# Correlation products of 128 channels, written as pairs of 64-channel products in the two column halves of the array

## The chip, the cores and the metric

One core of one Trainium2 chip runs the whole program. The metric is the device time of one execution in microseconds; before the change it is 454.35 us (median of 3 runs, 454.26 to 454.91). The core's engines each follow their own instruction queue and meet at semaphores: TensorE (PE, with its weight loads listed apart as PEld), VectorE (DVE), ScalarE (ACT), GpSimd (POOL) and SyncE (SP), which issues most of the transfers.

## What is computed

The layer is a cross attention by autocorrelation followed by a mixture of experts. There are 32 sequences of 64 tokens with 512 channels, in 8 heads of 64 channels. The part that the change touches is this one:

```python
qf = jnp.fft.fft(q, axis=2)
kf = jnp.fft.fft(k, axis=2)
corr = jnp.fft.ifft(qf * jnp.conj(kf), axis=2).real      # per channel, over 64 lags
topk = int(C * np.log(L))                                 # 8
w, idx = jax.lax.top_k(corr.transpose(0, 1, 3, 2), topk)
w = jax.nn.softmax(w, axis=-1)
for i in range(topk):
    g = jnp.minimum(idx[:, :, None, :, i] + pos, L - 1)
    out = out + w[:, :, None, :, i] * jnp.take_along_axis(v, g, axis=2)
```

So for each sequence and channel there are 64 correlation values, the 8 largest of them become weights, and the values are shifted and summed with these weights. After that come a layer norm, a shared feed-forward block and 16 experts of which every token uses 2.

## The kernel before

The attention part runs in rounds, one per pair of sequences (128 tokens): `run(iteration)` calls each engine's `iteration` for n from -2 to 18, and the order of work on every engine is the order written there by hand. The Fourier transforms are matrix products. A round is a software pipeline: in round n TensorE makes the correlation of pair n, transposes the lag weights of pair n-1, transforms the context and the tokens of pair n+1, and turns the output of pair n-2.

In round n the order on TensorE is, by line:

- L584, the correlation: for 4 blocks of 128 channels and 2 sequences, `products_in` (96 spectral rows by 128 channels) is the stationary operand, the constant `corr` (96 rows by 64 lags) is streamed, and the result is 128 channels by 64 lags in `ps_corr`. These are 8 float32 products. In the trace each float32 product is two weight loads and two matmuls (called passes here), so 16 of each per round and 256 in all. It waits for the products of VectorE (L1046), which stand last in VectorE's round before.
- L597, four transposes of the lag weights, then (in every fourth round) small router products L609 or L616.
- L548, the context transform (two row halves of the array side by side), L556 with the lag weights, L645, L646, L536, L564 (the transform of the tokens, again two row halves), L666 (two products with 64 output channels, in the two column halves), L668, and L674 (four transposes).

VectorE in a round: L1053 and L1027 (residual and statistics of pair n-2), L1038 (the maxima, in two halves that wait for the two halves of L584), L1067 (the low part of the transposed lag weights, behind ScalarE's L870, which is behind L597), L1027, L1076, L1081, L1092 (marking the 8 largest), L1101, and the products L1046 that the next L584 needs. GpSimd's L1350 makes the lag weights that L597 transposes, and its L1354 the low part of the context that L548 needs. ScalarE's L874 and L875 copy what L548 made, ahead of the exponentials L881.

After the rounds come routing, a scatter of rows by GpSimd (L1381), the shared block and the experts (L536 again), all on TensorE in an order written out by hand.

Of the kernel before, what the change touches and what calls it, by code (L numbers as in the profile page):

```python
# [35 lines left out]
P = 128  # L36
SEQS, L, D = 32, 64, 512
# [23 lines left out]
EVEN = 96  # L61
HALF = 64
# [85 lines left out]
def build(nc, x, ctx, consts, gate, w_experts, sh_gu, sh_down, out):  # L148
    with ExitStack() as stack:
# [16 lines left out]
        def wait(eng, s, value):  # L166

            if not (isinstance(value, int) and value <= 0):
                eng.wait_ge(s, value)
# [12 lines left out]
        at, C = 0, {}  # L182
# [27 lines left out]
        def cut():  # L210
            b_at[0] += 1
            return arena[:, (b_at[0] - 1) * D:b_at[0] * D]
# [12 lines left out]
        products_in = [cut(), cut()]  # L225
# [104 lines left out]
        ps_in, ps_w, ps_corr = (ps_in0, ps_in1), (ps_w0, ps_w1), (ps_corr0, ps_corr1)  # L330
# [95 lines left out]
        def live(n, d):  # L426

            return n is None or 0 <= n + d < PAIRS
# [100 lines left out]
        def _(pe):  # L529
            mm = nc.tensor.matmul  # L530
# [41 lines left out]
            def iteration(h, b, n):  # L572
# [5 lines left out]
                if live(n, 0):  # L578
                    pe.wait_ge(products_ready, n + 1)
                    wait(pe, masked, 2 * n)  # L580
                    for c in range(KB):
                        for s in range(2):
                            at = c % 2 * P + s * L
                            last = mm(ps_corr[c // 2][:, at:at + L], products_in[s][0:EVEN, c * P:(c + 1) * P], C["corr"][0:EVEN, :],  # L584
                                      start=True, stop=True)
                        if c % 2:
                            last.then_inc(corr_psum, 1)
                if n == PAIRS:
                    shared_half(0, 0, 0, range(2, KB))
                if live(n, -1):  # L590
# [4 lines left out]
                    for c in range(KB):  # L595
                        cols = slice(c * P, (c + 1) * P)
                        last = nc.tensor.transpose(ps_T[:, cols], lagw[:, cols], C["identity"])  # L597
# [6 lines left out]
                if parts_at(n):  # L604
                    pe.wait_ge(x2T_ready, n - 2)
                    pe.wait_ge(resid_ready, n - 1)
                    for c in range(KB):
                        rows = slice(c * GW, (c + 1) * GW)
                        last = mm(ps_out[rows, :].rearrange("p (t n) -> p t n", t=GT), gate_sb[:, rows], shared_tokens((n - 3) // GT, c),  # L609
                                  start=True, stop=True, skip_group_check=True)  # L610
                    last.then_inc(logits_psum, 1)
                if sums_at(n):
                    pe.wait_ge(logits_ready, router_steps(n - 1))
                    pe.wait_ge(resid_ready, n - 1)
                    for t in range(GT):
                        last = mm(ps_out[:, t * E:(t + 1) * E], router_parts[:, t * P:(t + 1) * P], C["router"], start=True, stop=True)  # L616
                    if not single_at(n):
                        last.then_inc(logits_psum, 1)
                if single_at(n):
# [3 lines left out]
                    for c in range(KB):  # L623
                        last = mm(ps_out[:, GT * E:(GT + 1) * E], turned[:, c * P:(c + 1) * P], gate_sb[:, c * GW:c * GW + E],
                                  start=c == 0, stop=c == KB - 1)
# [43 lines left out]
                if live(n, -2):  # L669
                    pe.wait_ge(x2n_ready, n - 1)  # L670
                    wait(pe, lagwT_lo_ready, min(n, PAIRS))
                    for c in range(KB):
                        cols = slice(c * P, (c + 1) * P)
                        last = nc.tensor.transpose(ps_T[:, cols], x2n[n % 2][:, cols], C["identity"])  # L674
                    last.then_inc(x2T_psum, 1)

            def shared_tokens(g, c, where=x2T):

                cols = where[:, bass.ds(g * GT * D, GT * D)]
                return cols.rearrange("p (t c n) -> p c t n", t=GT, c=KB)[:, c]  # L680
# [53 lines left out]
            pe.wait_ge(matrices_lo_ready, 1)  # L734

            run(iteration)

            shared_half(0, 1, 0, range(3, KB))
# [30 lines left out]
            def weights_at(j):  # L769
                return pe.value_load(tile_at[0:1, j:j + 1], min_val=0, max_val=(RING - 1) * SLOT)  # L770
# [26 lines left out]
            at = [weights_at(0)]  # L797
# [641 lines left out]
```

## Time and profile before

| what | value |
|---|---|
| median of 3 runs | 454.35 us (454.26 to 454.91) |
| profiled execution, its own time | 453.6 us |
| span in its trace, first to last instruction | 451.8 us |
| around the span (453.6 - 451.8) | 1.8 us |
| mean granted TensorE clock | 0.989 of full |
| TensorE busy | 436.0 us (97%) |
| VectorE, ScalarE, GpSimd busy | 282.6, 230.4, 253.6 us |
| L584: matmuls, loads | 256 of 273 ns, 256 of 192 ns on average |

Busy time is the union of an engine's instructions, and the end of a matmul is modelled, so a TensorE that is busy all the time may still wait a little inside. The granted clock tells which stretches ran at half speed. A duration of one instruction is longer than its share of a stream, because instructions overlap: the spacing of starts is what counts for the time of a row of them.

### The profile page before, as it was taken

To read this page: it belongs to the slowest core of one execution; us is meant where nothing else is said; L and a number is where in the kernel's file an instruction comes from. 1 tells how busy PE (TensorE), PEld (TensorE's weight loads), DVE (VectorE), ACT (ScalarE), POOL (GpSimd) and SP (SyncE) were. 2 spreads that over 40 slices of the span, in tenths; PEclk is the share of its full clock that TensorE was granted. 3 is DMA by queue.
4 is the path that set the end of the run, shared out by engine and by line. 5 is a ranking of instruction groups with operands and counts; after the bars stand their busy time and mean duration, and the time that the engine had idled before them with its cause. 6 is when DMAs were issued, how large, how long until landed. Compare 5 with 4: busy or idle time off the path is not lost.

```text
span 451.8 us, 8726 instructions
## 1 busy us (share of the span) xinstructions
PE 436.0 (97%) x2412; PEld 320.8 (71%) x2412; DVE 282.6 (63%) x936; ACT 230.4 (51%) x551; POOL 253.6 (56%) x328
## 2 busy tenths in 40 slices
PE   7899999999999999889999999999999999999996
PEld 3555555665655564435888889999999999888885
DVE  3689998899899845287723364444444444139775
ACT  5457776666777625552123336665566656331220
POOL 3346666656566516606677349988877400067770
PEclk9989999999999969999999999999999999999999
DMA  6246655556653220023996579999998642258993
GB/s 229 93 124 235 203 176 177 185 171 225 194 181 121 106 81 38 33 94 139 334 364 239 188 295 309 308 325 311 314 331 304 207 161 107 91 149 262 298 302 120
DMA packets 41453, 91.75 MB, mean 203 GB/s; under 512 B 5056, under 2 KB 5184, under 8 KB 41408
## 3 DMA queue, kind: packets, MB, share of 16 engines
q1 hardware_dynamic: 33984, 61.84, 40.4%
q0 software_dynamic: 7424, 29.37, 19.6%
q8 instruction: 22, 0.36, 0.3%
q14 instruction: 23, 0.19, 0.2%
HBM read 49.77 MB, written 41.42 MB: 202 GB/s over the span
## 4 chain that ended last, share of the span: by engine, by line
PE 75%; POOL 7%; DVE 6%; issue 4%; DMA 3%; ACT 3%; DVEq 0%; SPq 0%; ACTq 0%; POOLq 0%
PE bank L536 38%; PE bank L584 6%; POOL x_slots L1381 6%; PE bank L766 4%; PE bank L668 4%; PE bank L548 3%; PE bank L564 3%; PE bank L556 3%; PE bank L666 3%; PE bank L645 2%; DMA x_slots<-spare,pos_i 2%; PE bank L597 2%; PE bank L689 2%; PE bank L674 1%; PE bank L788 1%
## 5 line engine op out<-in xcount | busy, mean ns | idle before, releaser
L536 PE MATMUL bank<-ring,xgT_hi 128*128 x376 | 69.4, 282 | 0.8 <-DVE xgT_lo L1163 0.8
L536 PEld LDWEIGHTS bank<-ring,xgT_hi 128*128 128x128 f32 x376 | 61.0, 189 | 4.9 <-issue 1.2
L536 PE MATMUL bank<-ring,xgT_lo 128*128 x188 | 53.0, 282 | 0.0
L1163 DVE TENSOR_TENSOR xgT_lo<-bank,xgT_hi 128x512 fp32r<-128x512 f32 x47 | 32.4, 691 | 32.2 <-ACT xgT_hi L944 30.6
L1408 POOL DMA_INDIRECT x2T<-y_rows,pos_i x16 | 16.5, 1033 | 43.7 <-DMA y_rows<-const_sb 39.1
L536 PE MATMUL bank<-tokens_hi,shgu_hi 128*128 128x512 f32 x96 | 37.4, 390 | 0.0
L536 PE MATMUL bank<-tokens_hi,shgu_lo 128*128 128x512 f32 x96 | 37.4, 389 | 0.0
L536 PE MATMUL bank<-x2T_lo,shgu_hi 128*128 128x512 f32 x96 | 37.4, 389 | 0.0
L1253 DVE TENSOR_TENSOR act_both<-bank,silu_sb 128x128 f32<-128x128 f32 x47 | 13.7, 291 | 36.5 <-ACT silu_sb L949 36.5
L536 PEld LDWEIGHTS bank<-ring,xgT_lo 128*128 128x128 f32 x188 | 35.7, 190 | 0.0
L949 ACT ACTIVATE silu_sb<-bank 128x128 f32<-128x128 f32 x47 | 13.0, 278 | 43.3 <-PE bank L536 43.3
L584 PE MATMUL bank<-const_sb,arena 96*128 96x64 f32 x256 | 30.7, 273 | 3.7 <-DVE arena L1101 1.9
L584 PEld LDWEIGHTS bank<-const_sb,arena 96*128 96x128 f32 x256 | 29.8, 192 | 6.1 <-issue 5.0
L536 PE MATMUL bank<-ring,actT_hi 128*128 x94 | 33.6, 438 | 0.0
L939 ACT CAST act_hi<-sh_act 128x512 fp32r<-128x512 f32 x15 | 9.3, 620 | 46.1 <-DVE sh_act L1022 46.1
L944 ACT CAST xgT_hi<-bank 128x512 fp32r<-128x512 f32 x47 | 27.5, 587 | 7.4 <-PE bank L766 7.3
L689 PE MATMUL bank<-x2T,shgu_sb 128*128 128x512 f32 x64 | 30.8, 627 | 0.3 <-DVE sh_act L1022 0.3
L1345 POOL TENSOR_TENSOR arena<-arena 128x512 f32<-128x512 f32 x16 | 20.4, 1276 | 17.4 <-ACT arena L889 17.4
L1381 POOL DMA_INDIRECT x_slots<-shgu_sb,pos_i x24 | 24.9, 1036 | 7.3 <-issue 7.3
L881 ACT ACTIVATE arena<-bank,top_neg 128x64 f32<-128x64 f32 x128 | 28.1, 347 | 0.0
L1092 DVE MATCH_REPLACE8 bank<-top_v,bank 128x64 f32<-128x64 f32 x128 | 25.9, 222 | 0.3 <-issue 0.3
L1027 DVE BATCH_NORM_STATS2 stats<-resid 128x6 f32<-128x512 f32 x32 | 22.0, 689 | 5.8 <-DMA resid<-x 3.5
(181 smaller groups left out, 1137.2 us busy)
## 6 DMA issues: line engine op xcount, KB each, us to landing
x_slots<-x2T SPq DMA_DIRECT2D x47, 256.0 KB, 3.3
x2T<-x_slots SPq DMA_DIRECT2D x39, 256.0 KB, 4.5
x2T<-w_experts POOLq DMA_DIRECT2D x8, 768.0 KB, 6.8
spare<-w_experts POOLq DMA_DIRECT2D x8, 768.0 KB, 7.3
y_rows<-xg_sb SPq DMA_DIRECT2D x24, 256.0 KB, 4.2
y_rows<-const_sb SPq DMA_DIRECT2D x23, 256.0 KB, 3.4
resid<-x SPq DMA_DIRECT2D x16, 256.0 KB, 2.8
arena<-ctx SPq DMA_DIRECT2D x16, 256.0 KB, 3.0
```

The lines of the kernel that those rows point to most:

```text
L536: last = mm(ps, a[i], b[k], start=start and n == 0, stop=stop and n == len(terms) - 1)
L584: last = mm(ps_corr[c // 2][:, at:at + L], products_in[s][0:EVEN, c * P:(c + 1) * P], C["corr"][0:EVEN, :], start=True, stop=True)
L668: mm(ps_out[:, :], C["out_rest"], w_rest, start=False, stop=True, skip_group_check=True).then_inc(out_psum, 1)
L689: last = mm(ps[:, :].rearrange("p (t n) -> p t n", t=GT), shgu_sb[:, col:col + P], shared_tokens(g, c), start=c == 0, stop=c == KB - 1)
L766: last = nc.tensor.transpose(ps_xgT[j % 2][:, cols], xg[j % XG][:, cols], C["identity"])
L881: last = nc.scalar.activation(segs(expz)[:, s], lags_of(s // KB)[:, s % KB], ACT.Exp, bias=top_neg[:, s:s + 1], scale=1.0)
L944: copy(xgT_halves[j % 2][0], ps_xgT[j % 2][:, :]).then_inc(xgT_hi_ready, 1)
L1027: nc.vector.bn_stats(stats[which][:, :], src).then_inc(stats_done[which], 1)
L1092: last = nc.vector.match_replace(lags_of(k)[:, at], tops[:, s], lags_of(k)[:, at], TAKEN)
L1163: tt(dst, src, hi.bitcast(F32), ALU.subtract).then_inc(done, 1)
L1345: tt(w_rest, w_rest, ctx_rest[(n - 1) % 3], ALU.mult).then_inc(out_rest_ready, 1)
L1381: nc.gpsimd.indirect_dma_start(x_slots[:, :], bass.IndirectOffsetOnAxis(ap=pos_i[:, k * PAIRS + t:k * PAIRS + t + 1], axis=0), row_buffer( ...
```

## The change

Each of the 8 products of a round is written as two, one for each half of its 128 channels. The half decides which 64 columns of `products_in` are loaded and to which 64 partitions of `ps_corr` the result goes, and with that which column half of the array works. The streamed operand is the same for both. Everything that reads `ps_corr` finds the same values in the same place, and the semaphore `corr_psum` is still raised by the last product of a pair of blocks. `skip_group_check` only tells the builder that two groups share a bank.

```diff
                     for c in range(KB):
                         for s in range(2):
                             at = c % 2 * P + s * L
-                            last = mm(ps_corr[c // 2][:, at:at + L], products_in[s][0:EVEN, c * P:(c + 1) * P], C["corr"][0:EVEN, :],
-                                      start=True, stop=True)
+                            for channels in range(2):
+                                rows, first = slice(channels * HALF, (channels + 1) * HALF), c * P + channels * HALF
+                                last = mm(ps_corr[c // 2][rows, at:at + L], products_in[s][0:EVEN, first:first + HALF], C["corr"][0:EVEN, :],
+                                          start=True, stop=True, skip_group_check=True)
                         if c % 2:
                             last.then_inc(corr_psum, 1)
```

No instruction changes its place among the others; lines behind the edit have numbers two higher. On TensorE, at the end of round 0 and the start of round 1 (`const_sb` holds `corr`, `arena` holds `products_in`; a row gives the shape of the output and how many such products follow each other):

```order
 L564 MATMUL bank<-silu_sb,const_sb 96x512 x2
 L570 MATMUL bank<-x2T 128x512 x2
-L584 MATMUL bank<-const_sb,arena 128x64 x8
-L597 MATMUL bank<-const_sb,arena 128x128 x4
+L586 MATMUL bank<-const_sb,arena 64x64 x16
+L599 MATMUL bank<-const_sb,arena 128x128 x4
 L548 MATMUL bank<-xgT_hi 128x512 x2
 L548 MATMUL bank<-xgT_lo,xgT_hi 128x512 x2
```

Eight products of 128 by 64 became sixteen of 64 by 64, between the same neighbours. In the trace that will be 32 loads and 32 matmuls a round in place of 16 and 16.

## Rows read from the trace of the kernel before

**Rows 1.** Busy time in one round: PE, PEld, DVE, ACT, POOL, then clock.

```profile
59.36:68.80 9.44, 9.44 (x55) 5.38 (x54) 8.81 (x39) 6.92 (x18) 6.11 (x14) 1.00 0.61 191
```

**Rows 2.** Chain that ended last, that round: start, us, engine, line.

```profile
58.92 0.44 PE bank L674 x4
59.36 1.75 PE bank L584 x16
61.11 0.44 PE bank L597 x4
...
68.36 0.44 PE bank L674 x4
```

**Rows 3.** Loads by line and shape: count, busy us, mean ns of one.

```profile
L584 PEld LDWEIGHTS bank<-const_sb,arena 96*128 96x128 f32 x256 | 29.8, 192 | 6.1 <-issue 5.0 <-DVE arena L1046 1.1
L668 PEld LDWEIGHTS bank<-arena,const_sb 128*128 128x128 f32 x32 | 4.8, 188 | 14.0 <-POOL arena L1345 14.0
L666 PEld LDWEIGHTS bank<-arena,const_sb 128*64 128x64 f32 x64 | 3.3, 134 | 14.9 <-issue 14.9
L609 PEld LDWEIGHTS bank<-x2T,gate_sb 128*32 128x32 f32 x24 | 0.5, 108 | 0.5 <-issue 0.5
```

**Rows 4.** Timeline of the load engine around one L584: start, us.

```profile
68.54 1.86 PEld L584 LDWEIGHTS bank<-const_sb,arena 96*128 96x128 f32 x16
70.27 0.20 PEld L597 LDWEIGHTS bank<-const_sb,arena 128*128 128x128 f32 x1
```

**Rows 5.** Timeline: column halves (L666) and the full array (L668).

```profile
66.17 1.08 PE L666 MATMUL bank<-arena,const_sb 128*64 128x512 f32 x4
...
67.23 1.13 PE L668 MATMUL bank<-arena,const_sb 128*128 128x512 f32 x2
```

**Rows 6.** Timeline at the router product L609, in four column quarters.

```profile
70.72 0.27 PE L597 MATMUL bank<-const_sb,arena 128*128 128x128 f32 x1
...
70.92 0.16 PEld L609 LDWEIGHTS bank<-x2T,gate_sb 128*32 128x32 f32 x8 [0.17 <-issue]
...
71.37 0.61 PE L609 MATMUL bank<-x2T,gate_sb 128*32 128x512 f32 x4
71.91 0.50 PE L548 MATMUL bank<-xgT_hi 64*128 64x512 f32 x2
```

**Rows 7.** Timeline of VectorE where it waits in that round.

```profile
61.26 0.62 DVE L1038 MAX8 top_v<-bank 128x8 f32<-128x64 f32 x4 [0.16 <-PE bank L584]
62.21 0.69 DVE L1067 TENSOR_TENSOR shd_lo<-bank,shd_hi 128x512 fp32r<-128x512 f32 x1 [0.33 <-ACT shd_hi L870]
```

**Rows 8.** Timeline of ScalarE, where it waits in that round.

```profile
61.59 0.58 ACT L870 CAST shd_hi<-bank 128x512 fp32r<-128x512 f32 x1 [1.60 <-PE bank L597]
```

**Rows 9.** Chain of the first rounds.

```profile
11.52 1.97 PE bank L584 x16
...
20.16 1.97 PE bank L584 x16
...
22.87 1.60 PE bank L548 x6
...
30.80 2.00 PE bank L584 x16
```

**Rows 10.** Timeline of GpSimd in round 1.

```profile
21.27 1.27 POOL L1354 TENSOR_TENSOR xgT_lo<-arena,xgT_hi 128x512 fp32r<-128x512 f32 x1
```

**Rows 11.** Busy time in two stretches, columns as in rows 1.

```profile
22.10:25.60 3.50, 3.50 (x17) 2.20 (x15) 2.02 (x6) 1.69 (x4) 0.89 (x3) 0.51 0.56 143
162.00:168.90 6.90, 6.90 (x19) 3.52 (x19) 0.91 (x2) 1.53 (x8) 0.88 (x4) 0.51 0.00 0
```

**Rows 12.** Timeline of TensorE ahead of the first of these stretches.

```profile
20.16 1.97 PE L584 MATMUL bank<-const_sb,arena 96*128 96x64 f32 x16 [1.94 <-DVE arena L1101]
```

**Rows 13.** Chain behind the rounds: the same product L689 twice.

```profile
163.11 3.60 PE bank L689 x4
...
173.09 1.72 PE bank L689 x4
```

## Prediction

> **What bounds the kernel now.** I read the chain that ended last first, then the busy time of one round, then the waits. From round 3 to round 15 the chain is TensorE alone: L674, L584, L597, L548 and so on, each starting where the one before ended, with 1.75 us for the 16 passes of L584 and 9.44 us for the round [rows 2]. The busy time says the same: TensorE 9.44 of 9.44 us [rows 1]. So a microsecond taken from L584 is taken from the round, as long as nothing else needs the 9.44 us. The nearest other engine is VectorE, 8.81 us busy, with two waits of 0.16 and 0.33 us, both of them behind L584: the second maxima wait for its second half, and L1067 waits for ScalarE's L870, which waits for L597, which follows L584 [rows 7]. ScalarE and GpSimd have over 2.5 us free.
>
> **What a pass of L584 costs, and why.** The loads of one L584 are 16 in 1.86 us, of which the last one takes 0.19 by itself: (1.86 - 0.19) / 15 = 0.111 us from load to load [rows 3, 4]. What part of this is the load? Across shapes a load lasts 188 ns with 128 columns, 134 with 64 and 108 with 32, whatever else happens: (188 - 108) / 96 = 0.83 ns a column [rows 3]. So 128 columns take 0.107 us of the array and 64 take 0.053. The streamed side: L674's four transposes with 128 columns come every 0.44 / 4 = 0.11 us [rows 2], or 0.86 ns a column, so the 64 lags need about 0.054 us. Load and stream together would be 0.16; the spacing is 0.111. The loads thus run beside the matmuls, and L584 is bound by its loads, with 0.004 to spare. This is what the edit attacks: it halves the columns of each load, and leaves the streamed 64.
>
> **What the edit makes of it.** There are 32 passes of 0.053 (load) beside 0.054 (stream). With the same 0.004 on top I take 0.058 us a pass in one column half; the bounds are 0.054 (no bubble) and 0.066 (two bubbles and a little more, since neither side has slack any longer). All then hangs on whether the two halves work at the same time. Two places of this trace say so. L666 has two products in the two column halves, 4 passes of 512 columns, and takes 1.08 us; L668, one product on the full array and 2 passes of 512, takes 1.13 [rows 5]. The second half costs nothing. And L609 has four products in four column quarters: 8 loads of 0.108 us lie within 0.16 us, and the second four of its 8 matmuls end 1.06 us after the start (71.37 + 0.61 - 70.92) [rows 3, 6]. So 16 passes in each half, beside each other: 16 x 0.058 = 0.93 us. What neither place shows is a long stream of such pairs with only 64 columns each; that is the main doubt, and a rival below.
>
> **What it adds.** Changing how the array is divided has a price. Where L584 is followed by L597, both on the whole array, the load of L597 starts at once (70.27, in the middle of the last passes) [rows 4]. Where L597 is followed by L609, in column quarters, the last L597 matmul starts at 70.72, streams 0.11, and the first load of L609 comes at 70.92: 0.09 us of nothing [rows 6]. From L609 to L548 (row halves) it is the same: the last four matmuls start from 71.37 on, they stream 512 x 0.83 = 0.43, and L548 comes at 71.91, 0.11 later with the spread of the four starts in it. After such a break the first load is not hidden either. Now L584 gets both: L674 to the halves (0.09, and 0.05 for the first load) and the halves to L597 (0.09, and 0.11 for its first load).
>
> Sum for a regular round: 0.09 + 0.05 + 0.93 + 0.09 + 0.11 = 1.27 us in place of 1.75, so 0.48 less. By the bounds of a pass it is 0.35 to 0.54 less. The issue of 64 instructions in place of 32 I cost at nothing, because L609's eight loads were issued within 0.16 - 0.11 = 0.05 us [rows 6]; at that rate 32 take 0.2 us. If that cover is gone, it is the first rival.
>
> **Who is late next.** VectorE has to give back the same 0.48. Its 0.16 goes, since both halves of L586 end long before the maxima ask. Its 0.33 goes if L870 comes earlier, and L870 sat idle 1.60 us for L597 [rows 8], so it moves by the full 0.48. That makes 0.49 for VectorE: just enough. L874 and L875 follow TensorE's L548, so the exponentials and GpSimd's products behind them move along. I take 0.48, with VectorE as the cap: more than 0.49 a round is not to be had.
>
> **First rounds.** In rounds 0 and 2 TensorE waits for VectorE's products, so the break ahead of L584 costs nothing. Round 0: 1.97 [rows 9] becomes 0.05 + 0.93 + 0.09 = 1.07 (the break ahead of L548 was there before), 0.90 less. Round 2: 2.00 becomes 1.18, 0.82 less. In round 1 L548 needs GpSimd's L1354, which ends at 21.27 + 1.27 = 22.54 [rows 10], and it starts at 22.87 in the chain [rows 9]: 0.33 at most, and I take 0.3. Together 2.0.
>
> **Sum.** 13 x 0.48 + 2.0 = 8.2 us. The profiled execution took 453.6 (span 451.8 and 1.8 around it), so 445.4; the median of the runs lies 0.75 above that execution, which gives **446.2 us**. What stands behind the rounds is one chain through TensorE, GpSimd's scatter and the experts, with no clock of its own, so I let it move as a whole.
>
> **A rule that speaks against it.** The first doubt is whether a load in one half may run beside a matmul in the other, as both use the same 96 rows. The rows show loads beside matmuls on the same rows: 0.111 us from load to load against 0.16 for both in L584, and in L609 the second set of four loads has ended 0.16 us after the start, while the first set of matmuls streams 0.43 [rows 4, 6]. The Trainium skill, in "TensorE: Matmul & The Clock Gate", Part 3, The mechanism, states that a weight load overlaps a matmul in flight only when the row groups differ. By that rule the two halves, which share their row groups, would take turns, and the time would be that of the last rival; the trace disagrees with it at both places.
>
> **Rivals.**
> *The halves take turns in a long stream* (slower). L609 and L666 are short bursts. If the queue does not reach far enough ahead to keep both halves fed, 32 passes follow each other: 32 x 0.058 = 1.86, the stage 0.09 + 0.05 + 1.86 + 0.09 + 0.11 = 2.20, that is 0.45 more in 13 rounds and about 0.1 in the first: 454.35 + 6.0 = 460.4. It decides from (1.75 - 0.34) / 16 = 0.088 us for a pair of passes on: above that the edit loses. For it: no pair of 64 by 64 in this trace. Against it: both bursts overlap fully. Chance 0.08.
> *VectorE binds earlier.* If L1067 still waits for ScalarE, only 0.16 comes back: 13 x 0.16 + 2.0 = 4.1, 450.3. For it: VectorE is busy 8.81 of what would be 8.96. Against it: L870 waits for TensorE alone. Chance 0.07.
> *The clock.* Two stretches run at half speed (1.2 of 2.4 GHz), 3.5 and 6.9 us long [rows 11]. Ahead of the first TensorE had waited 1.94 us for VectorE [rows 12]; ahead of the second it was busy. L689 takes 3.60 us in the second and 1.72 outside it [rows 13]. A denser L584 with breaks around it may move such a stretch. One more of 3.5 us costs up to 1.7 (447.9), one more of 6.9 up to 3.4 (449.6); without the second it would be 442.8. Chance 0.14 that it matters by over 1 us.
> *Loads and matmuls take turns on the same rows.* Then every pass costs 0.053 + 0.054 = 0.107 and the halves do not overlap: 32 x 0.107 = 3.4, the stage 3.76, 2.0 more in each of 16 rounds: 454.35 + 32 = 486. Rows 4 and 6 speak against it. Chance 0.03.
>
> **Chances and range.** Forecast 0.64 (its own range 445.5 to 448, from a pass of 0.054 to 0.066 with VectorE's cap); clock 0.14, VectorE 0.07, turns 0.08, loads 0.03; the rest, 0.04, is an overlap that just pays for the breaks. A measurement of this kernel tells about 0.2% (0.9 us) from no change. Faster: 0.64 + 0.14 + 0.07 = 0.85; same 0.04; slower 0.11. The range takes in the forecast, VectorE's bound and most of the clock cases: 442.5 to 450.5; what is left out is both kinds of turns, no change, and some of the clock.
>
> **What would show it.** L586 has 512 loads of about 134 ns and 512 matmuls, and a round's 32 loads lie within about 1.0 us, with each pair of halves some 0.01 us apart and pairs 0.058 apart. The chain has about 1.1 us for L586 and a break before it and behind it. VectorE's wait for the second maxima is gone and that for L870 nearly so; regular rounds last 8.9 to 9.0 us. I am wrong if the loads of one round stretch over 1.4 us, if TensorE waits anew in the round (for VectorE's L1067 or GpSimd's L1354), or if a half-speed stretch comes or goes.

## The result and the profile after

The changed kernel takes 443.47 us (median of 4 runs, 441.31 to 444.17) where the kernel before took 454.63 beside it: 0.9761 of its time, 95% interval 0.9731 to 0.9791. It is faster by 2.4%. The forecast was 446.2, so its direction is confirmed and its size was 2.7 us short.

The profiled execution took 443.76 us with a span of 441.9 (before 453.6 and 451.8). First the chain of waits of the kernel after (start, us, engine, line), in the first rounds and in one regular round:

```profile
11.78 1.15 PE bank L586 x32
...
19.60 1.71 PE bank L586 x32
21.31 1.05 PE bank L599 x4
22.36 1.40 PE bank L548 x6
...
56.16 0.44 PE bank L676 x4
56.60 1.08 PE bank L586 x32
57.68 0.59 PE bank L599 x4
58.27 0.90 PE bank L548 x6
...
65.08 0.44 PE bank L676 x4
65.52 1.08 PE bank L586 x32
```

TensorE is still the whole chain. The stage fell from 1.75 us [rows 2] to 1.08, and L599 behind it rose from 0.44 to 0.59, because the break from the column halves to the whole array now stands in it. Together 2.19 became 1.67. The round, from one L586 to the next, lasts 65.52 - 56.60 = 8.92 us instead of 9.44. (Over the regular rounds it is 8.92 for 9.43.)

The passes, from the view of one line's instructions (count, least, median and most ns of one) and from the timeline of the load engine around one L586:

```profile
L586 PEld LDWEIGHTS bank<-const_sb,arena x512: 132/138/231, 11.7 to 151.7; 96*64 96x64 f32 x171
L586 PE MATMUL bank<-const_sb,arena x512: 221/222/316, 11.8 to 151.8; 96*64 96x64 f32 x171
```

```profile
64.92 0.36 PEld L676 LDWEIGHTS bank<-const_sb,arena 128*128 128x128 f32 x3 [0.29 <-issue]
65.45 1.01 PEld L586 LDWEIGHTS bank<-const_sb,arena 96*64 96x64 f32 x32 [0.17 <-issue]
66.53 0.31 PEld L599 LDWEIGHTS bank<-const_sb,arena 128*128 128x128 f32 x3
```

The 32 loads of a round lie within 1.01 us. The last one takes 0.14 by itself, so the 16 pairs come (1.01 - 0.14) / 15 = 0.058 us apart, twice the rate of the 16 loads before, 0.111 apart [rows 4]. Two loads of 0.138 us start in every 0.058: the halves do work beside each other. Ahead of L586 the load engine now stands idle for 0.17 us, "issue", where L584's loads followed L674's at once; that is the break.

VectorE and ScalarE in the same round (a bracket at the row's end would tell a wait):

```profile
58.26 0.59 DVE L1040 MAX8 top_v<-bank 128x8 f32<-128x64 f32 x4
58.92 0.69 DVE L1069 TENSOR_TENSOR shd_lo<-bank,shd_hi 128x512 fp32r<-128x512 f32 x1
```

```profile
58.30 0.59 ACT L872 CAST shd_hi<-bank 128x512 fp32r<-128x512 f32 x1 [1.08 <-PE bank L599]
```

No bracket is left of VectorE's two waits [rows 7]; ahead of L1069 some 0.07 us remain (58.26 + 0.59 = 58.85, and 58.92). ScalarE's idle time ahead of L872 fell from 1.60 [rows 8] to 1.08.

Last, the busy time of the regular round and of the later half-speed stretch (columns as in rows 1):

```profile
56.60:65.52 8.92, 8.92 (x71) 4.62 (x72) 8.69 (x39) 6.93 (x18) 6.12 (x14) 1.00 0.63 201
176.90:183.80 6.90, 6.90 (x16) 3.49 (x15) 3.27 (x43) 3.82 (x9) 3.62 (x3) 0.51 0.53 190
```

VectorE is busy 8.69 of 8.92 us. And the stretch of 6.9 us at 1.2 instead of 2.4 GHz, which before began at 162 us [rows 11], now begins at 177.

**Where the 9.84 us of the profiled pair are.** Read from the start of the first matmul of L584 (L586) in each round (the chain puts some of these starts up to 0.2 us later):

| part of the span | before | after | gain |
|---|---|---|---|
| start to round 0 | 11.52 | 11.78 | -0.26 |
| round 0 to round 3 | 28.81 | 26.91 | 1.90 |
| round 3 to round 15, 12 rounds | 118.32 | 112.15 | 6.17 |
| round 15 to the rank product (L743, now L745) | 37.92 | 35.43 | 2.49 |
| behind it | 255.2 | 255.6 | -0.4 |

The last row but one holds the thirteenth regular round, 0.51. The other 2.0 us come from no product of the edit, and the experiments go into them.

### The profile page after: what moved, and what is told of

The parts are those of the page before. It is cut to its first block, busy times and chain, and to the rows that moved or that the text cites. A ratio compares the mean times of both kernels' runs of the same rounds, so it can differ in the third digit from the quotient of the medians.

```text
span 441.9 us, 9238 instructions
## 1 busy us (share of the span) xinstructions
PE 428.1 (97%) x2668; PEld 309.5 (70%) x2668; DVE 281.0 (64%) x936; ACT 230.5 (52%) x551; POOL 254.8 (58%) x328
## 4 chain that ended last, share of the span: by engine, by line
PE 77%; POOL 8%; DVE 4%; issue 4%; ACT 3%; DMA 2%; DVEq 0%; ACTq 0%; POOLq 0%
PE bank L536 39%; POOL x_slots L1383 6%; PE bank L768 4%; PE bank L670 4%; PE bank L586 4%; PE bank L548 3%; PE bank L564 3%; PE bank L691 3%; PE bank L668 3%; PE bank L556 3%; PE bank L599 2%; PE bank L647 2%; DMA x_slots<-spare,pos_i 2%; PE bank L676 2%; PE bank L570 1%
## 5 line engine op out<-in xcount | busy, mean ns | idle before, releaser
L851 ACT ACTIVATE silu_sb<-bank 128x512 f32<-128x512 f32 x16 | 9.5, 596 | 30.7 <-PE bank L536 26.9
L536 PE MATMUL bank<-shd_hi,act_hi 128*128 128x512 f32 x64 | 25.4, 397 | 0.0
```

The costliest lines, as they stand in the source:

```text
L536: last = mm(ps, a[i], b[k], start=start and n == 0, stop=stop and n == len(terms) - 1)
```

## Experiments

Two theories stand at first. The one of the prediction: each half takes its passes 0.058 us apart beside the other, two breaks cost 0.09 us and a load each, and VectorE is the next bound. Its rivals: the halves profit only because they alternate pass by pass (the queue reaches only a little way ahead); or VectorE already binds and hides part of the gain. And for the 2.0 us: the half-speed stretch moves with the program, or it moves by chance.

The edits are shown against the changed kernel, unless the text says otherwise; `...` stands for lines left out.

### Does the order of the passes matter?

```diff
-                    for c in range(KB):
-                        for s in range(2):
-                            at = c % 2 * P + s * L
-                            for channels in range(2):
+                    for k in range(2):
+                        for channels in range(2):
+                            for c in range(2 * k, 2 * k + 2):
+                                for s in range(2):
+                                    at = c % 2 * P + s * L
...
```

The same products, but four of the lower half (8 passes), then four of the upper.

> Each round makes four lower halves one after the other and then four upper halves, in place of lower and upper in turn; nothing else changes. My theory is that the two halves run beside each other because neighbours in the program go to different halves. If the queue reaches only a few instructions ahead, eight passes of one half pass before the other half is fed, the spacing of passes stays 0.058 us but 32 follow each other: the stage grows from 1.08 to about 2.0 us, the regular round from 8.92 to about 9.8 us, and the time to about 457. Rival: the queue finds work for the free half however far it stands (16 instructions here): the stage stays near 1.1 us and the time within 1 us of the changed kernel's 443.5.

Measured: 448.57 us (446.92 to 451.22), 0.9861 of before [0.9807, 0.9915]. Its chain in a round:

```profile
59.07 1.47 PE bank L587 x32
60.54 0.58 PE bank L599 x4
...
68.38 1.47 PE bank L587 x32
```

1.47 us lies between the two extremes of 1.1 (any distance is bridged) and 2.0 (the halves take turns); neither holds. Two pieces of its timeline, cut off while the stage runs: the loads up to 59.27 and the matmuls up to 59.83.

```profile
59.00 0.37 PEld L587 LDWEIGHTS bank<-const_sb,arena 96*64 96x64 f32 x5 [0.17 <-issue]
```

```profile
59.00 1.02 PE L587 MATMUL bank<-const_sb,arena 96*64 96x64 f32 x20
```

The first five loads come singly, 0.058 us apart (5 in the first 0.27). But by 0.83 us 20 matmuls have started. In program order the first 16 are 8 of the lower half and then 8 of the upper, and at 0.058 each they alone need 15 x 0.058 = 0.87. So passes of one half start before passes of the other that precede them in the program. One matmul can be told apart in the trace: the one that raises `corr_psum` first is the 16th of the round in the program. Here it is the 19th to start, in each of the 16 rounds; in the changed kernel it is the 16th. The Trainium skill, in "TensorE: Matmul & The Clock Gate", Part 3, The mechanism, states that matmuls start and end strictly in program order; the count of this run speaks against it for column halves. The first load of the upper half stands beside the sixth of the lower (both at 59.29), and it is the same at the next two changes of half (59.57 and 59.86). So three passes overlap at each of the three changes, and 32 - 3 x 3 = 23 passes in turn need 23 x 0.058 = 1.33, with 0.14 of break and first load 1.47, as measured. TensorE's queue, I read from this, reaches about 3 passes past those that can't yet go.

A shorter run tests the reach: two products of one half (4 passes), then two of the other.

```diff
                     for c in range(KB):
-                        for s in range(2):
-                            at = c % 2 * P + s * L
-                            for channels in range(2):
+                        for channels in range(2):
+                            for s in range(2):
+                                at = c % 2 * P + s * L
...
```

> Two products of one half, then two of the other (four passes of one half in a row), between one (the change) and four (448.6 us, a stage of 1.47 us). In the run of four the second half's first load came after five of eight passes, so the queue seems to reach three passes ahead. Theory by that reach: the second half starts one pass late and then both are always fed, the stage is 1.10 to 1.20 us and the time 443 to 445. Rival: each change of half costs a fixed part, so that the stage lies half way, 1.25 to 1.30 us, and the time at 445 to 447.

Measured: 443.59 us (441.97 to 445.31), 0.9783 [0.973, 0.9835]; in the chain:

```profile
56.93 1.13 PE bank L586 x32
...
65.89 1.13 PE bank L586 x32
```

1.13 us against 1.08: runs of four passes are nearly bridged by a reach of about three, as that theory had it. The halves need not alternate pass by pass, only within the reach.

### What a pass costs and what the breaks cost

Column quarters instead of halves: the load of 32 columns is shorter still, and the streamed 64 lags stay.

```diff
-                            for channels in range(2):
-                                rows, first = slice(channels * HALF, (channels + 1) * HALF), c * P + channels * HALF
+                            for channels in range(4):
+                                rows, first = slice(channels * 32, (channels + 1) * 32), c * P + channels * 32
...
```

> Four column quarters of 32 channels in place of two halves. Theory: a pass costs the longer of its load and its stream plus 0.004 us; the load falls from 0.053 to 0.027 us, the stream of 64 lags stays 0.054, so the spacing in one quarter stays 0.058 us, the stage stays about 1.05 us, the time 443 to 444. Rival: loads still bind, then the spacing falls to about 0.031 us and the stage to about 0.65 us (the time may move less, if VectorE now binds the round). Second rival: 128 instructions a round are too many to issue, then the stage grows above 1.2 us and the time rises with it, 0.1 us a round giving 1.6 us.

Measured: 441.61 us (441.39 to 443.22), 0.9719 [0.967, 0.9767].

```profile
56.25 1.03 PE bank L586 x64
57.28 0.59 PE bank L599 x4
...
65.11 1.03 PE bank L586 x64
```

1.03 us against 1.08, and a round of 65.11 - 56.25 = 8.86. Half the columns again bring only 0.05: the 64 streamed lags bind now (in one quarter a load comes every 0.056 us, their stream needs 0.054), no longer the loads. The same kernel once more:

> The quarters once more, as the measure beside the run before it and against 0.9749 to 0.9761 of the halves. Theory: regular rounds of 8.87 us against 8.92, so 0.7 us less than the halves: 442 to 442.5, a ratio of 0.972 to 0.975. Rival: no difference that can be told.

It gave 441.73 us (441.35 to 442.29, 6 runs), 0.9737 [0.9708, 0.9765]: the same.

Next, two blocks of channels as before the change and two in halves. The breaks stay whole, and only half of the passes gain.

```diff
                     for c in range(KB):
+                        parts, width = (1, P) if c < 2 else (2, HALF)
...
-                            for channels in range(2):
+                            for channels in range(parts):
...
```

> Only the last two of the four channel blocks are split, the first two stay whole. This separates the breaks from the gain of a pass. Theory: 8 whole passes of 0.111 us, then 8 pairs of 0.058, and the breaks and unhidden loads stand in full (0.14 between whole and halves, 0.20 behind): 0.89 + 0.14 + 0.47 + 0.20 = 1.70 us in place of 1.75, so the regular round is 9.35 to 9.45 us and the time 452.5 to 454.5. Rival: the breaks are nearly free and the gain follows the split part, half of 0.51 us a round: regular rounds of 9.18 us, time near 449.

Measured: 451.07 us (448.54 to 452.16, 8 runs), 0.9925 [0.9896, 0.9954].

```profile
60.36 1.46 PE bank L587 x24
61.82 0.59 PE bank L600 x4
...
69.66 1.46 PE bank L587 x24
```

The stage with its second break is 1.46 + (0.59 - 0.44) = 1.61 us, 0.14 less than 1.75, and the round 9.30 is 0.13 less: a quarter of the whole edit's 0.51 for half of the products. A fixed price of the breaks explains it: half of the 1.75 - 0.93 = 0.82 that the passes give is 0.41, less 0.15 at each end, 0.11. The expectation had the stage at 1.70 and the round at 9.35 to 9.45, its rival (breaks nearly free) at 9.18: the breaks are a price, but a smaller one. Of the 0.09 in the stage, 0.05 is the break behind L586, which the expectation took as dear as the forecast did.

### Was VectorE the cap?

One reduction more on VectorE in each round, into a tile that nobody reads, ahead of the sums of the exponentials:

```diff
+                    nc.vector.reduce_sum(top_s2[:, :], segs(top_e[:, :]), axis=AX.X)
                     nc.vector.reduce_sum(top_s[:, :], segs(top_e[:, :]), axis=AX.X).then_inc(top_sum_ready, 1)
...
```

> The changed kernel with one VectorE instruction more in each round: the sum of the 8 exponentials (0.21 us in the timeline, about 0.13 from start to start) done twice, once into a tile that nobody reads. Theory: VectorE has no wait left in the regular round of 8.92 us, so it binds together with TensorE and the round grows by the whole instruction: 9.04 to 9.10 us, the time by 2 to 3 us to 445 to 446. Rival: TensorE alone binds and VectorE has slack that does not show as a wait: the round stays at 8.92 to 8.95, the time within 1 us of 443.

Measured: 443.21 us (441.81 to 444.47), 0.9791 [0.9748, 0.9833]. VectorE's timeline and the busy time of a round:

```profile
63.06 0.21 DVE L1099 TENSOR_REDUCE top_s<-top_e 128x8 f32<-128x64 f32 x1
63.18 0.21 DVE L1100 TENSOR_REDUCE top_s<-top_e 128x8 f32<-128x64 f32 x1
```

```profile
56.59:65.50 8.91, 8.91 (x70) 4.61 (x72) 8.77 (x40) 6.93 (x18) 6.12 (x14) 1.00 0.66 205
```

The extra reduction takes 0.12 us of VectorE (63.18 - 63.06), and the round is 8.91, no longer than 8.92. The other engine, two transposes more among those of L599:

```diff
-                    for c in range(KB):
+                    for c in (0, 1, 0, 1, 2, 3):
...
```

> The changed kernel with two of the four transposes of the lag weights done twice, 0.22 us of TensorE more in each round behind the correlation; nothing reads anything else. Theory: TensorE is the chain, the round grows by 0.2 us to 9.1 to 9.15 and the time by 3 to 3.5 us to 446 to 446.5. Rival: VectorE binds the round by itself now, TensorE has slack: the round stays near 8.92 to 9.0 and the time under 445.

Measured: 446.67 us (446.24 to 447.5), 0.986 [0.9818, 0.9902].

```profile
57.57 1.08 PE bank L586 x32
58.65 0.81 PE bank L599 x6
...
66.71 1.08 PE bank L586 x32
```

L599 grew by 0.81 - 0.59 = 0.22, and the round to 9.14: all of it is in the time. TensorE alone binds the changed kernel. How far VectorE is from binding, four reductions tell (0.5 us; the edit above with four unread tiles), in the changed kernel and in the kernel before:

> The changed kernel with four of VectorE's sums added in each round, 0.5 us in place of 0.12. One of them cost nothing, so VectorE did not bind the round; this shows how far its slack goes. If VectorE was just behind TensorE (about 0.2 us, the break ahead of the correlation that its products may now use up), the regular round grows to 9.15 to 9.25 us and the time to 446 to 449. Rival: VectorE has 0.5 us and more to spare, then the round stays under 8.97.

> The same four sums in the kernel before, where VectorE waits 0.16 and 0.33 us a round for what follows the correlation. If these waits are slack of the whole round, up to 0.5 us more of VectorE costs almost nothing: the regular round stays at 9.43 to 9.50. If the added work stands behind the waits on the way from ScalarE's copy to the products and cannot use them, it costs in full: 9.85 to 9.95 us, 457 to 462 in all.

Measured: 446.12 us for the changed kernel (one run, 453.53 for before beside it) and 462.69 for the kernel before with them (one run). The chains, the changed kernel first:

```profile
58.13 1.15 PE bank L587 x32
...
64.77 0.50 DVE top_s L1100 x4
...
66.17 1.16 DVE arena L1049 x2
67.37 1.15 PE bank L587 x32
```

```profile
63.47 2.00 PE bank L585 x16
...
70.82 0.50 DVE top_s L1098 x4
...
72.21 1.16 DVE arena L1047 x2
73.42 2.00 PE bank L585 x16
```

The changed kernel's round is 67.37 - 58.13 = 9.24, 0.32 longer for 0.50 more work: VectorE had 0.18 us to spare. The kernel before went from 9.43 to 9.95, the whole 0.5: it had nothing to spare on VectorE, though VectorE waited twice a round, and it still does here:

```profile
65.62 0.63 DVE L1039 MAX8 top_v<-bank 128x8 f32<-128x64 f32 x4 [0.16 <-PE bank L585]
66.57 0.69 DVE L1068 TENSOR_TENSOR shd_lo<-bank,shd_hi 128x512 fp32r<-128x512 f32 x1 [0.33 <-ACT shd_hi L871]
```

The waits of 0.16 and 0.33 us stand unchanged, with 0.5 us of added work. They lie in a loop: products of VectorE, L584, L597, L870, L1067, the rest of VectorE's round, products again. Work added in that loop lengthens it, and the waits stay. In the kernel before this loop is as tight as TensorE's own row of work, though the chain names TensorE alone. In its trace VectorE's products end at 67.26 + 1.23 = 68.49, and the first load of L584 starts 0.05 us later, at 68.54 [rows 4]. In the two kernels above, where VectorE stands in the chain, it is as close: 66.17 + 1.16 = 67.33 and 67.37, 72.21 + 1.16 = 73.37 and 73.42. In the changed kernel the products end at 63.97 + 1.23 = 65.20, and the first load of L586 starts at 65.45:

```profile
67.26 1.23 DVE L1046 TENSOR_TENSOR arena<-bank,arena 96x512 f32<-96x512 f32 x2
```

```profile
63.97 1.23 DVE L1048 TENSOR_TENSOR arena<-bank,arena 96x512 f32<-96x512 f32 x2
```

The edit shortened L584 with L597 by 0.52 in both loops, and the load of L586 now stands behind the break ahead of it and no longer behind VectorE. Of the 0.25 us some 0.2 are free, which agrees with the 0.18 of the round.

### The half-speed stretch

The same two kernels were run again, unchanged.

> The changed kernel once more, unchanged, for a second profile. Theory: the rounds gain 0.51 us each again (8.3 us in all), and what the first profile gained beyond that lies in where the 6.8 us half-speed stretch falls, behind the rounds. If that place is a matter of chance, it differs in this profile; if it belongs to the program, it falls at about 177 us again. Time 441 to 444.5 either way.

> The kernel before once more, for a second profile. Theory: the half-speed stretch of 6.8 us that stood at 162 us belongs to the program and stands there again, on matmuls that nothing covers, where the changed kernel has it near 176 us; from the last round to the rank product the changed kernel is then about 2 us quicker for that alone. Rival: the place is chance, then it is elsewhere and the difference behind the rounds is gone or reversed. Time 452 to 456.

The changed kernel: 442.87 us (442.48 to 443.17), 0.9749 [0.97, 0.9798]. The kernel before: 454.93 (one run, span 453.1). In the chain of the kernel before the stage is what it was, 1.73 to 1.74 us, but its half-speed stretches lie elsewhere (columns as in rows 1):

```profile
13.00:19.80 6.80, 6.80 (x22) 3.63 (x22) 2.14 (x11) 3.65 (x13) 1.52 (x6) 0.50 0.45 154
187.10:193.90 6.80, 6.80 (x18) 4.02 (x16) 2.69 (x35) 3.55 (x9) 3.73 (x3) 0.50 0.41 128
```

They begin at 13.0 and 187.1 us in place of 22.1 and 162.0 [rows 11], in the same program. That the place belongs to the program, as I had expected, is wrong there. In the changed kernel the late stretch came back close to its place (177.0 and 175.7), and the early one, at 20.0 in the first trace, is missing in the second. What the late one does to the time from round 15 to the rank product:

| kernel | stretch behind the rounds | round 15 to rank product |
|---|---|---|
| before | 162.1 | 37.92 |
| before, again | 187.1 | 35.91 |
| after | 177.0 | 35.43 |
| after, again | 175.7 | 35.45 |
| after with one more reduction | none | 34.11 |
| runs of two | none | 34.18 |

Take 34.11, and 34.11 + 0.51 = 34.62 for the longer L584 before: the stretch costs 1.3 us in both traces of the kernel after, 1.3 in the second trace of the kernel before, and 3.3 in its first, where it fell on products that follow each other without a wait (L624, L689, L556, L645; L689 alone took 3.60 for 1.72 us [rows 13]). At the later place TensorE has waits of 0.51 and 1.21 us when no stretch is there (the run with one more reduction), and they take up a part of it. So 2.0 of the 9.84 us between the two profiled executions are the place of a stretch, and in the kernel before this place changes from one execution to the next.

Has the edit a part in it? In its second trace the kernel before lost at the front what it saved behind: from round 0 to round 3 it took 30.53 us for 28.81, with the stretch at 13.0, so that the rank product starts at 196.68 there and at 196.57 in the first. And the medians, 454.63 and 443.47, lie 11.2 apart, 2.6 more than the 8.6 of the rounds; the second time, 454.19 and 442.87, they lie 11.3 apart. One stretch that fell well does not explain both. The mean granted clock, which is on record for single executions, says more. Of 32 executions of the kernel before none has more than 0.989: 14 have 0.985, with a median of 454.4 us, and 13 have 0.989, with 453.2. Of 8 of the changed kernel six have 0.991 or 0.992 and two 0.988. So the changed kernel runs less at half speed as a rule, and I estimate from the 1.2 us between 0.985 and 0.989 that this is worth about 1 us of the 2.6. Why it does so is not shown, and the rest of the 2.6 stays open.

### A version that beats both

If a row of passes with short streams is bound by its loads, the router products are such a row too: 16 experts are streamed against 128 columns. Quarters for L584 and for these two:

```diff
-                        last = mm(ps_out[:, t * E:(t + 1) * E], router_parts[:, t * P:(t + 1) * P], C["router"], start=True, stop=True)
+                        for channels in range(4):
+                            rows, first = slice(channels * 32, (channels + 1) * 32), t * P + channels * 32
+                            last = mm(ps_out[rows, t * E:(t + 1) * E], router_parts[:, first:first + 32], C["router"], start=True, stop=True, skip_group_check=True)
...
-                        last = mm(ps_out[:, GT * E:(GT + 1) * E], turned[:, c * P:(c + 1) * P], gate_sb[:, c * GW:c * GW + E],
-                                  start=c == 0, stop=c == KB - 1)
+                        for channels in range(4):
+                            rows, first = slice(channels * 32, (channels + 1) * 32), c * P + channels * 32
+                            last = mm(ps_out[rows, GT * E:(GT + 1) * E], turned[:, first:first + 32], gate_sb[:, c * GW:c * GW + E],
+                                      start=c == 0, stop=c == KB - 1, skip_group_check=True)
```

> Quarters for the correlation and for the two router products too (the sums in rounds 7, 11 and 15, the single products in rounds 15 to 18), which load 128 columns to stream 16. Theory: a pass there falls from 0.10 to about 0.031 us, 8 passes with the break ahead from 0.80 to about 0.37 us, so about 0.4 us off in rounds 7 and 11, 1.0 in round 15 and 0.4 each in rounds 16 and 17, up to 2.6 us against quarters alone: 439 to 441. Rival: other engines set those rounds (the copies of the logits on ScalarE, routing on VectorE), then it is within 0.7 us of quarters alone.

Measured: 438.97 us (438.38 to 440.27, 6 runs), 0.9679 [0.9649, 0.9709], the fastest of all. In the chain of a round with the sums, first the kernel after the change, then this one:

```profile
76.70 0.59 PE bank L599 x4
77.28 0.80 PE bank L618 x8
```

```profile
75.42 1.03 PE bank L586 x64
76.45 0.59 PE bank L599 x4
77.04 0.38 PE bank L620 x32
```

The sums fell from 0.80 to 0.38 us, and the two of the regular rounds that have them from 9.67, with quarters for L584 alone, to 9.25.

## Why the prediction was right, and where it was not

**The pass, 0.058 us a pair: right, and shown.** 32 loads in 1.01 us are 0.058 a pair. With quarters the stage barely falls, so load and stream were as close to each other as 0.053 and 0.054 said. All passes use the same 96 rows, and in one half a pass comes every 0.058 us, where load and stream one after the other would need 0.053 + 0.054 = 0.107. The Trainium skill, in "TensorE: Matmul & The Clock Gate", Part 3, The mechanism, would let a load overlap a matmul only where the row groups differ. The trace doesn't agree with it, as in the kernel before.

**The halves beside each other: right.** The rival of the turns gave 460.4. It falls for this order of the passes. But the doubt behind it, how far the queue reaches, was real: in runs of four products the same edit has a stage of 1.47.

**The break ahead, 0.09 + 0.05: right.** 1.08 us in the chain, against 0.09 + 0.05 + 0.93 = 1.07. The Trainium skill, in "TensorEngine Tiling (Array Packing)", Key Properties, says that a change of the tiling mode drains TensorE; the trace agrees, with a load engine that is idle for 0.17 us ahead of L586.

**The break behind, 0.09 + 0.11: too much.** L599 takes 0.59 us for 0.44, so 0.15 and not 0.20. The 0.11 for a first load that nothing hides was taken from the products' loads of 128 columns. L599's are transposes, and the load of one lasts 0.140 us (median) where L670's, also of 128 columns, last 0.188. The stage and its break cost 1.08 + 0.15 = 1.23 for 1.75, where the forecast said 1.27: 0.52 a round for 0.48, in the trace 0.51.

**VectorE as the cap, "more than 0.49 a round is not to be had": this step failed.** Its working took the two waits, 0.16 + 0.33, for all that VectorE can give back. From the start of L1053 to that of L1067 VectorE took 3.23 us in the kernel before (58.98 to 62.21) and takes 2.55 in the changed kernel with four reductions (58.00 to 60.55), where neither wait is left: that is 0.68. A bracket tells the idle time alone; without a wait an instruction also starts some 0.08 us before the one ahead of it ends (L1067 lasts 0.69 us and the next starts 0.61 after it). The halves give 0.51 and the quarters 0.56, and the changed kernel still has about 0.18 us of VectorE to spare. The rival in which VectorE binds earlier (450.3) falls with it. What the forecast did have right is that both waits would go.

**First rounds, 2.0: measured 1.9.** In round 0 the stage is 1.15 for 1.97 [rows 9], in round 1 it is 1.71, and L599 takes 1.05 behind it in a half-speed stretch that began at 20.0; L548 starts at 22.36 for 22.87. From round 0 to round 1 the gain is 0.82 for 0.90. The other two parts can't be told apart from the stretches there: in the second trace of the changed kernel, which has no early stretch, round 0 to round 3 take 26.17 us and not 26.91. That 1.9 met 2.0 is in part luck.

**The sum.** The edit's own rounds gave 1.90 + 6.17 + 0.51 = 8.6 for 8.2. The other 2.3 us of the miss lie outside the products: 2.0 by the place of the half-speed stretch behind the rounds, 0.7 lost at both ends of the span, and 1.0 from the step that carried the 0.75 us between the profiled execution and the median before over to the kernel after, whose profiled execution lies 0.29 above its median. The clock was named as a rival, with 442.8 if the second stretch went away. It did not go; it fell on a cheaper place. So the measured time lies below the range that the forecast gave to itself, 445.5 to 448, and inside the stated 442.5 to 450.5 by the part that was left to the clock. (The 445.5 doesn't follow either: with the cap, 13 x 0.49 + 2.0 = 8.4 us, the lower end would be 446.0.)

## What to carry to other kernels

Where a row of small products is bound by its weight loads (the stream shorter than the load), splitting the stationary columns over the column halves or quarters of the array lets the loads run beside each other; it costs two breaks of some 0.15 us, so it needs a row long enough to pay them, with the halves alternating within about three passes. A wait on an engine is not its slack: if it lies in a loop through the engine that binds, add work to that engine and see whether the round grows. Before a difference of 2 us is given to an edit, look where the half-speed stretches lie in both traces.

## What the runs showed of the hardware

- Passes in different column halves start out of program order, up to about 3 passes ahead: in runs of 8 passes the 16th of the program starts as the 19th. The stage takes 1.08 us alternating, 1.13 in runs of 4 passes and 1.47 in runs of 8.
- The load of a transpose with 128 columns takes 0.140 us, that of a product with as many 0.188.
- The half-speed stretch of 6.8 us changes its place from one execution of a kernel to the next (the kernel before: 162.1 or 187.1 us), and costs 1.3 or 3.3 us by the place. It can also be missing: the kernel with quarters has one at 176.6 in its first trace and none behind the rounds in its second.
- The kernel before has a mean granted clock of at most 0.989 in 32 executions, the changed one 0.991 or 0.992 in six of eight.
